# A selective-scan language-model tower on eight cores: GpSimd takes half of a step's decay product, and the other half's decay stays in PSUM

## The edit

GpSimd now computes V of the whole first half, in two instructions of 256 columns; VectorE adds U to each of them by itself, so that each addition follows its own piece. VectorE computes V of the second half only. ScalarE's exp of the second half no longer goes to SBUF: it is written in place over dt in its PSUM bank, and VectorE reads it there. A step now has one dt bank for both halves, one after the other, and steps alternate between the two banks. AR holds the first half only. ScalarE now issues its two exps at the end of a step's list, the second half of step T+2 and the first half of step T+3. The tables of slots are made again for all engines.

```diff
-POOL_COLS = 256
...
-PE_LATE = {"xm0": 0, "xm1": 2, "z0": 5, "z1": 5, "dt0": 7, "dt1": 8, "bt": 9, "bc": 11, "xt": 13}
+PE_LATE = {"xm0": 2, "xm1": 4, "z0": 7, "z1": 7, "dt0": 8, "dt1": 8, "bt": 9, "bc": 10, "xt": 12}
-ACT_LATE = {"xnT": 0, "xm": 3, "cv0": 3, "silu": 7, "dtx": 11, "na": 11, "e": 11, "bc": 13, "xt": 14, "hi_xb": 14,
-            "ln": 15, "mid_xb": 19, "hi_dt": 21, "mid_dt": 23}
-POOL_LATE = {"w": 16, "r1_xb0": 19, "r1_xb1": 19, "cl0": 19, "cl1": 19, "lo_xb0": 21, "lo_xb1": 23, "r1_dt": 23,
+ACT_LATE = {"xnT": 1, "xm": 7, "cv0": 7, "silu": 8, "dtx": 9, "na": 10, "e": 10, "bc": 12, "xt": 13, "hi_xb": 14,
+            "ln": 15, "mid_xb": 19, "hi_dt": 23, "mid_dt": 24}
+POOL_LATE = {"w": 16, "r1_xb0": 16, "r1_xb1": 19, "cl0": 19, "cl1": 20, "lo_xb0": 23, "lo_xb1": 24, "r1_dt": 24,
              "lo_dt": 25}
-POOL_FILL = {"cs1": 10, "cs2": 15, "cs3": 25, "cs0": 28}
+POOL_FILL = {"cs1": 5, "cs2": 12, "cs3": 22, "cs0": 27}
...
-        AR = sb("AR", [128, A_RING, HALVES, PH * D])
+        AR = sb("AR", [128, A_RING, PH * D])
...
-        dt_ready = sem("dt_ready")
+        dt_ready = [sem(f"dt_ready_{e}") for e in range(HALVES)]
-        a_ready = sem("a_ready")
+        a_ready = [sem(f"a_ready_{e}") for e in range(HALVES)]
...
-        def exps(T, e):
-            return HALVES * (T - 1) + e + 1
+        def pool_part(T, g):
+            return PH * (T - 1) + g + 1
+        def dt_bank(T):
+            return DT[T % len(DT)]
...
-                        sp.wait_ge(dt_ready, HALVES * (n - 1) * TU)
+                        for e in range(HALVES):
+                            sp.wait_ge(dt_ready[e], (n - 1) * TU - 1)
...
             def scan_step(m, t):
                 T = m * TU + t
-                pool.wait_ge(a_ready, exps(T, 0))
-                pool.wait_ge(h_pool_done, T)
-                stand(pool, "pool")
-                cols = slice(0, POOL_COLS)
-                tt(V[:, 0, cols], AR[:, T % A_RING, 0, cols], HR[:, (t - 1) % H_RING, 0, cols], ALU.mult).then_inc(v_pool_done, 1)
+                pool.wait_ge(a_ready[0], T)
+                for g in range(PH):
+                    if g == 0:
+                        pool.wait_ge(h_pool_done, T)
+                    else:
+                        pool.wait_ge(h_done, H_CREDIT + HALVES * (T - 1) + 1)
+                    stand(pool, "pool")
+                    cols = slice(g * D, (g + 1) * D)
+                    tt(V[:, 0, cols], AR[:, T % A_RING, cols], HR[:, (t - 1) % H_RING, 0, cols],
+                       ALU.mult).then_inc(v_pool_done, 1)
             pool.wait_ge(idx_loaded, 16)
...
                 for step in table.get(t, []):
                     step(n, first)
-            def scan_step(T):
+            def exp_pool(T):
                 if T >= SEQ:
                     return
-                for e in range(HALVES):
-                    act.wait_ge(dt_ready, HALVES * T + e + 1)
-                    if T > A_RING:
-                        act.wait_ge(v_done, HALVES * (T - A_RING) + e + 1)
-                        if e == 0:
-                            act.wait_ge(v_pool_done, T - A_RING)
-                    f(AR[:, T % A_RING, e], DT[e % len(DT)][:, :], ACT.Exp, scale=ACOL[:, 0:1]).then_inc(a_ready, 1)
+                act.wait_ge(dt_ready[0], T)
+                if T > A_RING:
+                    act.wait_ge(v_pool_done, pool_part(T - A_RING, PH - 1))
+                f(AR[:, T % A_RING], dt_bank(T)[:, :], ACT.Exp, scale=ACOL[:, 0:1]).then_inc(a_ready[0], 1)
+            def exp_in_place(T):
+                if T >= SEQ:
+                    return
+                act.wait_ge(dt_ready[1], T)
+                f(dt_bank(T)[:, :], dt_bank(T)[:, :], ACT.Exp, scale=ACOL[:, 0:1]).then_inc(a_ready[1], 1)
             for t in range(TU):
                 run(EARLY, 0, t, first=True)
...
             f(ACOL[:, 0:1], ACOL[:, 1:2], ACT.Copy, scale=-1.0).then_inc(decay_ready, 1)
             act.wait_ge(decay_ready, 2)
             act.wait_ge(back_loaded, 16 * len(BACK_WEIGHTS))
+            for T in range(1, AHEAD + 1):
+                exp_pool(T)
             for T in range(1, AHEAD):
-                scan_step(T)
+                exp_in_place(T)
             for m in range(UNITS):
                 for t in range(TU):
-                    scan_step(m * TU + t + AHEAD)
                     if m:
                         for step in BACK.get(t, []):
                             step(m - 1)
...
                         run(LATE, m + 1, t)
                     if m + 2 < UNITS:
                         run(EARLY, m + 2, t)
+                    exp_in_place(m * TU + t + AHEAD)
+                    exp_pool(m * TU + t + AHEAD + 1)
             first, second = range(UNITS - 1, TILES)
             for k in range(HC):
...
             def scan_step(m, t):
                 T = m * TU + t
-                if T == 0:
-                    nc.vector.sem_inc(v_done, HALVES)
-                else:
-                    for e in range(HALVES):
-                        dve.wait_ge(a_ready, exps(T, e))
-                        dve.wait_ge(h_done, H_CREDIT + HALVES * (T - 1) + e + 1)
-                        cols = slice(POOL_COLS if e == 0 else 0, PH * D)
-                        tt(V[:, e, cols], AR[:, T % A_RING, e, cols], HR[:, (t - 1) % H_RING, e, cols],
-                           ALU.mult).then_inc(v_done, 1)
+                if T:
+                    dve.wait_ge(a_ready[1], T)
+                    dve.wait_ge(h_done, H_CREDIT + HALVES * T)
+                    tt(V[:, 1], dt_bank(T)[:, :], HR[:, (t - 1) % H_RING, 1], ALU.mult).then_inc(v_done, 1)
                 dve.wait_ge(y_done, T + 1)
+                dve.wait_ge(u_ready, HALVES * T + 1)
+                for g in range(PH):
+                    if T:
+                        dve.wait_ge(v_pool_done, pool_part(T, g))
+                    cols = slice(g * D, (g + 1) * D)
+                    tt(HR[:, t % H_RING, 0, cols], V[:, 0, cols], u_bank(T, 0)[:, cols],
+                       ALU.add).then_inc(h_pool_done if g == 0 else h_done, 1)
                 if T:
-                    dve.wait_ge(v_pool_done, T)
-                dve.wait_ge(u_ready, HALVES * T + 1)
-                cols = slice(0, POOL_COLS)
-                tt(HR[:, t % H_RING, 0, cols], V[:, 0, cols], u_bank(T, 0)[:, cols], ALU.add).then_inc(h_pool_done, 1)
-                for e in range(HALVES):
-                    cols = slice(POOL_COLS if e == 0 else 0, PH * D)
-                    dve.wait_ge(v_done, HALVES * T + e + 1)
-                    dve.wait_ge(u_ready, HALVES * T + e + 1)
-                    tt(HR[:, t % H_RING, e, cols], V[:, e, cols], u_bank(T, e)[:, cols], ALU.add).then_inc(h_done, 1)
+                    dve.wait_ge(v_done, T)
+                dve.wait_ge(u_ready, HALVES * T + 2)
+                tt(HR[:, t % H_RING, 1], V[:, 1], u_bank(T, 1)[:, :], ALU.add).then_inc(h_done, 1)
             nc.vector.memset(XM[:], 0.0).then_inc(zeroed_dve, 1)
             for t in range(TU):
...
                     return
                 n, t = divmod(T, TU)
                 h, q = divmod(t, Q)
-                if T == 0:
-                    nc.tensor.sem_inc(dt_ready, 1)
-                    return
-                if e == 0 and (q == 0 or T == 1):
-                    pe.wait_ge(decay_rows[n % 2][h], (n // 2 + 1) * (16 * NB * PARTS))
-                if T > 1:
-                    pe.wait_ge(a_ready, exps(T, e) - len(DT))
-                elif e >= len(DT):
-                    pe.wait_ge(a_ready, exps(T, 0))
-                mm(DT[e % len(DT)][:, :], SEL[:, q, :], DTR[:, n % 2, h, PH * e:PH * (e + 1)], start=True, stop=True
-                   ).then_inc(dt_ready, 1)
+                if e == 0:
+                    if q == 0 or T == 1:
+                        pe.wait_ge(decay_rows[n % 2][h], (n // 2 + 1) * (16 * NB * PARTS))
+                    if T > len(DT):
+                        pe.wait_ge(v_done, T - len(DT))
+                else:
+                    pe.wait_ge(a_ready[0], T)
+                mm(dt_bank(T)[:, :], SEL[:, q, :], DTR[:, n % 2, h, PH * e:PH * (e + 1)], start=True, stop=True
+                   ).then_inc(dt_ready[e], 1)
             def scan_y(m, t):
...
             pe.wait_ge(zeroed_dve, 6)
             pe.wait_ge(zeroed_pool, 4)
             scan_u(0)
-            for T in range(AHEAD + 1):
-                for e in range(HALVES):
-                    scan_dt(T, e)
+            for T in range(1, AHEAD + 1):
+                scan_dt(T, 0)
+            for T in range(1, AHEAD):
+                scan_dt(T, 1)
             for m in range(UNITS):
                 for t in range(TU):
                     scan_u(m * TU + t + 1)
...
                         scan_y(m, t - 1)
                     elif m:
                         scan_y(m - 1, TU - 1)
-                    for e in range(HALVES):
-                        scan_dt(m * TU + t + AHEAD + 1, e)
+                    scan_dt(m * TU + t + AHEAD, 1)
```

(44 more changed lines are left out.)

## The program it belongs to

```python
def step(h, inp):
    dt_t, xc_t, B_t, C_t = inp
    A_bar = jnp.exp(A * dt_t[..., None])
    h = A_bar * h + xc_t[..., None] * B_t[:, None, :]
    y_t = jnp.einsum('bdn,bn->bd', h, C_t) + xc_t * Dp
    return (h, y_t)
...
h = h + attn(layernorm(h))      # 256 channels, 64 states
h = h + ffn(layernorm(h))       # 1024 hidden, a low-rank term per sequence, gelu
```

## Baseline

| | before |
|---|---|
| time, median of 3 runs | 852.7 us (852.63 to 852.8) |
| profiled execution, slowest core | 852.32 us, span 850.5 us |
| spans of the eight cores | 843.1 to 850.5 us |
| TensorE (PE) busy | 686.2 us, 81% |
| VectorE (DVE) busy | 708.3 us, 83% |
| ScalarE (ACT) busy | 496.8 us, 58% |
| GpSimd (POOL) busy | 339.7 us, 40% |
| chain that ended last | TensorE 39%, VectorE 24%, issue 18%, ScalarE 8% |

### Its profile

One profiled execution on the slowest core, in us unless ns is written; L12 is line 12 of the kernel. 1 busy time (PEld: TensorE's weight loads), 2 busy tenths in 40 slices (PEclk: granted clock), 3 DMA queues, 4 the chain that ended last, 5 costly groups with the idle time before them and its releaser, 6 DMA issues.

```text
span 850.5 us, 15908 instructions; the slowest of 8 cores (843.1 to 850.5 us)
## 1 busy us (share of the span) xinstructions
PE 686.2 (81%) x5054; PEld 356.0 (42%) x5138; DVE 708.3 (83%) x1578; ACT 496.8 (58%) x833; POOL 339.7 (40%) x427
## 2 busy tenths in 40 slices
PE   1714876788889898888988898888888898879898
PEld 0502321144435444444544443544444453424367
DVE  2133899999788999899999999999989997798851
ACT  1332775468373776568666677477656866445632
POOL 4051446334443447334643364334732363232210
PEclk9855897599889999999999999999999997989999
DMA  6155012510243112430153023401242015300000
GB/s 167 53 125 79 5 29 78 77 28 3 58 87 58 22 29 75 71 50 7 51 108 55 4 57 81 70 17 29 75 70 47 12 50 103 55 1 1 2 13 13
DMA packets 61907, 42.87 MB, mean 50 GB/s; under 512 B 25760, under 2 KB 57600, under 8 KB 60416
## 3 DMA queue, kind: packets, MB, share of 16 engines
q1 hardware_dynamic: 59440, 37.13, 22.8%
q10 hardware_dynamic: 1872, 4.20, 1.8%
q0 software_dynamic: 512, 0.53, 0.3%
HBM read 22.37 MB, written 19.40 MB: 49 GB/s over the span
## 4 chain that ended last, share of the span: by engine, by line
PE 39%; DVE 24%; issue 18%; ACT 8%; another core or an unknown queue 3%; DMA 2%; SPq 2%; POOL 1%; DVEq 1%; ACTq 0%; POOLq 0%
DVE HR L1105 9%; PE Y L1394 7%; DVE V L1093 6%; PE BA L1325 6%; PE DT L1374 6%; PE U L1354 5%; DVE HR L1100 4%; ACT AR L702 4%; PE FB L1298 2%; ACT L700 2%; PE BA L1298 2%; PE FB L1194 2%; PE Y L1388 1%; DMA DTR<-rows_x 1%
## 5 line engine op out<-in xcount | busy, mean ns | idle before, releaser
L702 ACT ACTIVATE AR<-DT,ACOL 128x512 f32<-128x512 f32 x510 | 321.2, 684 | 260.3 <-PE DT L1374 142.4
L645 POOL TENSOR_TENSOR V<-AR,HR 128x256 f32<-128x256 f32 x255 | 188.0, 737 | 416.4 <-DVE HR L1100 296.9
L1093 DVE TENSOR_TENSOR V<-AR,HR 128x256 f32<-128x256 f32 x510 | 295.4, 620 | 1.5 <-ACT AR L702 1.1
L1105 DVE TENSOR_TENSOR HR<-V,U 128x256 f32<-128x256 f32 (+1 forms) x512 | 259.1, 548 | 0.2
L1394 PE MATMUL Y<-HR,CS 128*32 128x256 f32 x2048 | 172.4, 410 | 0.0
L1354 PE MATMUL U<-RM,LS 18*128 18x256 bf16 x1024 | 104.2, 282 | 77.7 <-DVE HR L1105 67.7
L1374 PE MATMUL DT<-DTR,SEL 128*128 128x512 bf16 x426 | 147.1, 405 | 21.8 <-issue 12.8
L1100 DVE TENSOR_TENSOR HR<-V,U 128x256 f32<-128x256 f32 x256 | 106.4, 415 | 58.5 <-PE U L1354 56.7
L1354 PEld LDWEIGHTS U<-RM,LS 18*128 18x128 bf16 x1024 | 29.3, 93 | 177.2 <-DVE HR L1105 123.0
L1374 PEld LDWEIGHTS DT<-DTR,SEL 128*128 128x128 bf16 x510 | 32.1, 98 | 129.6 <-issue 74.4
L1394 PEld LDWEIGHTS Y<-HR,CS 128*32 128x32 f32 x2048 | 41.1, 110 | 56.5 <-issue 55.6
(11 more groups left out here) (142 smaller groups left out, 729.3 us busy)
## 6 DMA issues: line engine op xcount, KB each, us to landing
RM<-rows_x SPq DMA_DIRECT2D x64, 144.0 KB
LS<-rows_b SPq DMA_DIRECT2D x64, 72.0 KB
rows_x<-HI SPq DMA_DIRECT2D x16, 192.0 KB, 2.4
rows_x<-MID SPq DMA_DIRECT2D x16, 192.0 KB, 2.3
rows_x<-LO SPq DMA_DIRECT2D x16, 192.0 KB, 2.4
DTR<-rows_x SPq DMA_DIRECT2D x96, 32.0 KB, 6.4
W<-in_w ACTq DMA_DIRECT2D x2, 1024.0 KB, 8.0
rows_b<-HI SPq DMA_DIRECT2D x16, 96.0 KB, 2.3
```

The costliest lines, as they stand in the source:

```text
L645: tt(V[:, 0, cols], AR[:, T % A_RING, 0, cols], HR[:, (t - 1) % H_RING, 0, cols], ALU.mult).then_inc(v_pool_done, 1)
L702: return nc.scalar.activation(dst, src, func, **kw)
L1093: tt(V[:, e, cols], AR[:, T % A_RING, e, cols], HR[:, (t - 1) % H_RING, e, cols], ALU.mult).then_inc(v_done, 1)
L1105: tt(HR[:, t % H_RING, e, cols], V[:, e, cols], u_bank(T, e)[:, cols], ALU.add).then_inc(h_done, 1)
```

## On the chip

Change in run time: -1.0%.

The kernel after takes 844.48 us (842.34 to 845.78, 4 runs) against 852.75 us before (852.63 to 853.68, 4 runs): ratio 0.9898, 95% interval 0.9877 to 0.992. It is faster by 1.0%; the medians differ by 8.3 us (852.75 - 844.48), where some 40 us were forecast.

The account below looks back on a forecast made before the run. VectorE was taken to set the pace and TensorE's 2.5 us a step to bind next: at most 90 us back, over half lost to stalls and heavy TensorE steps, about 40 us remaining. Predicted 812 us, between 784 and 848 us.

Parts of the forecast that it names:

- the ceiling: Scan steps: with VectorE relieved, TensorE's work binds next, so at most 0.35 us a step, 90 us in all, comes back.
- heavy TensorE steps: Scan steps with much TensorE work: together with stalls from GpSimd and ScalarE, put at over half of the 90 us.
- 0.56 us a step off VectorE: VectorE in each scan step: 0.47 us from the dropped 256-column product plus 0.09 us from an operand in PSUM.
- The loop through U: VectorE's additions follow the start of TensorE's U by 0.53 us; the remaining product covers this, so it does not bind.
- TensorE's 2.5 us a step as the bound: Scan steps: TensorE's work stays at 2.5 us while VectorE's falls to about 2.2 us, so TensorE sets the pace.
- GpSimd's bunches: GpSimd's other work, 0.6 us a step on average, bunches in a unit's second half and will delay some steps.
- ScalarE's lost lead: Step T+2's second-half exp needs a just-freed bank; a gelu of 1.91 us can hold TensorE and, a step later, VectorE.
- The strongest way to the other side: Shared dt bank: ScalarE or GpSimd bunches stall the loop several us a unit; kernel near 870 us; slower had 0.13.

## Looking back

### Why the prediction was wrong in size

Direction and range held: 844.5 us lies between 784 and 848 us. The forecast gain of some 40 us was nearly five times what was measured, 8.3 us.

**The step that failed: the ceiling.** The prediction took VectorE as the engine that sets the pace, because it was busy 95.7 of 100 us, and TensorE's busy time as the next bound, so that up to 90 us could come back. With VectorE's 256-column product left out of the kernel before and given to no engine, it ended at 839.0 us, a ratio of 0.983: 14 us. Neither GpSimd's second piece nor the shared bank is in that kernel; the prediction had set the stalls from these, and heavy TensorE steps, at over half of the 90 us. So the main cause of the measured outcome is that work spared on VectorE mostly comes back as VectorE's waiting. Its busy time fell by 79 us in that run, and 67 of them came back as idle time: 49 before additions, 38 of these for TensorE's U, and 18 before the remaining product, mostly for the addition just in front of it. In the kernel after, 79 of 89 us came back. The scan is a loop through four in-order queues, and each cut in the kernel before brought less than it spared: 120 us of VectorE's work left out brought 14 us, 48 us of TensorE's 10.5 us, and 30 table loads of 1.28 us on ScalarE 15.5 us. VectorE's high busy share did not mean that its work set the time.

The forecast was read from the middle of the run. There, the 160 steps from the second half's addition of step 64 to that of step 224 took 461.3 to 463.2 us on the eight cores before and 454.8 to 460.9 us after, where 0.35 us a step would have been 56 us. With the product left out they took 460.7 to 460.8 us on seven cores, at a mean granted clock of TensorE of 0.96, and 450.5 us on the eighth, at 0.99; before, the clock was 0.98 or 0.99 on all. So on seven cores these steps took some 10 us longer, at the lower clock. Even the eighth core, with a span of 824.2 us against 843.1 to 850.5 us before, is far from 90 us. What else sets the pace of the middle steps was not isolated.

The 14 us were measured with the tables of slots of the kernel before (the lists that place the other work in the 32 steps of a unit). The new tables were run neither with that product left out nor in the kernel before, so a higher ceiling with slots made for it is not ruled out.

**0.56 us a step off VectorE.** Too large. The busy time fell by 89 us, 0.35 us a step: back to back, the product held 0.34 us and not its record of 472 ns. The 0.09 us for the operand in PSUM was not to be had in every step either: the median product of 512 columns took 685 ns before and 692 ns after, and the mean of 769 ns before came from some 30 products of up to 1.6 us. A step without other work went from 2.20 to 2.05 us only, since the product that is left needs the addition in front of it.

**The loop through U.** The prediction said that it does not bind. In part it did: with VectorE's product left out alone, additions waited 95.0 us for TensorE's U, in 83 of the 256 steps, against 56.7 us before.

**TensorE's 2.5 us a step as the bound.** Not shown. TensorE was busy 90.7 of 100 us in the middle of the kernel after, and 48 us of its work left out there brought 7.8 us. But its granted clock fell in that run from 0.935 and 0.936 on the two dies to 0.915 and 0.913, its busy time fell by 31 us only, and it waited 34.1 us for the dt rows of the next unit, against 13.5.

**GpSimd's bunches.** The prediction expected that GpSimd's other work, bunched in the second half of a unit, would delay some steps; that was small. VectorE's additions waited 10.8 us for GpSimd in the kernel after. What the prediction did not price was the other side of GpSimd's second piece: with the exps left in SBUF, GpSimd's pieces held up VectorE's product, which took 971 ns on average, and the kernel took 885.6 us.

**ScalarE's lost lead.** The prediction expected that a step's exp of the second half, which now needs a bank that the first half's exp has just left, can come late and hold VectorE. The mechanism was right: products that waited 1.5 us in all before waited 67.7 us after, 58.6 of them ended by the exp in place. With the table loads around gelu and silu left out, the idle time fell by 24 us. But the kernel gained only 9 us from that, less than the 15.5 us that the kernel before gained, as the additions then waited 21 us more.

**The strongest way to the other side.** It named 870 us, with every bunch of ScalarE's or GpSimd's work stalling the loop through the shared bank. With the tables of slots of the kernel before, the kernel after took 889.1 us, and VectorE's products waited 92 us. So the remade tables, of which the prediction said nothing, decide the sign. Taken in this order, in ratios to the kernel before: the product left out 0.983; GpSimd's two pieces 1.040; exp in place with one bank for both halves and the new order of exps 1.042; the remade tables 0.990. In another order the parts could have other prices.

### What to carry to other kernels

In a loop through several in-order queues, a busy share near 100% does not tell what a cut can bring: look at one clean step and ask what the next instruction would wait for if the one in front of it were gone, then at the steps that carry other work. When one buffer holds two things in turn, the lead that the two buffers gave is part of the price, and here it showed as waits at another engine's longest pieces of work. Where work is placed by hand in slots, a change of the loop has to be judged with slots made for it: the same kernel was 4% slower or 1% faster by the tables alone. And when work of TensorE is left out to see what it costs, its granted clock has to be read beside the time.

### What the runs showed of the hardware

An activation of 128x512 from PSUM took 660 ns when it wrote back to its PSUM bank and 681 ns when it wrote to SBUF. A VectorE product of 128x512 took 689 ns on average with one operand in PSUM beside GpSimd's two pieces a step, and 971 ns with both in SBUF beside the same pieces. With the table loads of ScalarE left out of the kernel after, a pause of 3.0 us of TensorE was followed by 3.5 us at a mean granted clock of 0.52, so that eight matmuls of 128x256 took 3.39 us, where six had taken 1.46 us shortly before; there the wait cost more than its own length. With 48 us of TensorE's work left out, its mean granted clock was 0.02 lower on both dies.
